# Rotary embedding with the sine product on VectorE and the sum on GpSimd, in a one-core decoder layer

**Profile.** How to read it: one execution, slowest core, us unless ns; L and a number is a source line. 1 busy time by engine, 2 the same in 40 slices (tenths; PEclk the granted TensorE clock), 3 DMA queues, 4 the chain that set the end, 5 groups by cost and what they waited for, 6 DMA issues and landing times.

```text
span 816.2 us, 14413 instructions
## 1 busy us (share of the span) xinstructions
PE 724.2 (89%) x4404; PEld 556.7 (68%) x4405; DVE 527.7 (65%) x1349; ACT 301.9 (37%) x599; POOL 226.9 (28%) x280
## 2 busy tenths in 40 slices
PE   4768989899988999889987756999999999999994
PEld 3635756677665767557754544888888888888883
DVE  3776877677767777676787552465656656656663
ACT  3324554424644346444466512222222222222220
POOL 0503433436235342543332240011111211111111
PEclk9859999999999999999999986899999999999998
DMA  8567443304532143412446310010010110111010
GB/s 242 154 177 210 130 131 78 78 2 130 157 100 53 24 130 87 142 43 63 120 131 216 103 61 17 14 37 25 26 39 26 39 39 26 39 31 33 30 34 3
DMA packets 41333, 65.70 MB, mean 80 GB/s; under 512 B 11207, under 2 KB 13255, under 8 KB 41296
## 3 DMA queue, kind: packets, MB, share of 16 engines
q1 hardware_dynamic: 36768, 56.85, 26.0%
q0 software_dynamic: 2800, 8.43, 2.8%
q10 hardware_dynamic: 1728, 0.01, 0.1%
HBM read 26.43 MB, written 14.46 MB: 50 GB/s over the span
## 4 chain that ended last, share of the span: by engine, by line
PE 77%; DVE 10%; issue 5%; ACT 2%; POOL 2%; DMA 2%; DVEq 0%; POOLq 0%; SPq 0%; ACTq 0%
PE A L451 11%; PE A L452 11%; PE A L453 11%; PE num L556 5%; PE B L521 5%; PE B L670 4%; PE den L556 4%; PE C L543 4%; DVE B L1067 2%; PE num L451 2%; PE num L453 2%; PE num L452 2%; PE C L453 2%; PE C L451 2%; PE C L452 2%
## 5 line engine op out<-in xcount | busy, mean ns | idle before, releaser
L451 PE MATMUL A<-arena 128*128 128x512 f32 (+2 forms) x472 | 178.9, 379 | 6.2 <-DVE arena L1293 2.9
L452 PE MATMUL A<-arena 128*128 128x512 f32 (+2 forms) x472 | 173.9, 368 | 0.0
L453 PE MATMUL A<-arena 128*128 128x512 f32 (+2 forms) x472 | 173.2, 367 | 0.0
L1067 DVE CUSTOM_DVE_ANT_0 B<-B,cst 128x128 f32<-128x128 f32 (+3 forms) x256 | 122.1, 509 | 52.6 <-PE B L521 50.4
L451 PEld LDWEIGHTS A<-arena 128*128 128x128 f32 x472 | 91.2, 193 | 25.8 <-issue 7.9
L1293 DVE TENSOR_TENSOR arena<-B,arena 128x512 fp32r<-128x512 f32 x77 | 53.0, 688 | 80.1 <-ACT arena L874 80.1
L788 ACT ACTIVATE probsA<-C 128x512 f32<-128x512 f32 (+1 forms) x128 | 62.2, 492 | 109.9 <-PE C L543 109.8
L521 PE MATMUL B<-arena 96*128 96x256 f32 (+2 forms) x256 | 80.3, 360 | 24.0 <-DVE mx L1067 21.8
L453 PEld LDWEIGHTS A<-arena 128*128 128x128 f32 x472 | 91.0, 193 | 14.8
L452 PEld LDWEIGHTS A<-arena 128*128 128x128 f32 x472 | 91.3, 193 | 11.9
L925 POOL TENSOR_TENSOR rope<-rope,cst 128x512 f32<-128x512 f32 x64 | 88.4, 1412 | 25.0 <-DVE rope L1046 25.0
(11 more groups left out here) (153 smaller groups left out, 1291.6 us busy)
## 6 DMA issues: line engine op xcount, KB each, us to landing
arena<-rope SPq DMA_DIRECT2D x192, 128.0 KB, 2.4
probsB<-sorted_rows SPq DMA_DIRECT2D x20, 256.5 KB, 2.7
sorted_rows<-ybuf SPq DMA_DIRECT2D x20, 256.0 KB, 4.0
x_in<-in_x_dram SPq DMA_DIRECT2D x4, 1024.0 KB, 6.6
rows<-in_x_dram SPq DMA_DIRECT2D x4, 1024.0 KB, 6.9
x_in<-in_ctx_dram SPq DMA_DIRECT2D x2, 1024.0 KB, 8.1
rope<-in_ctx_dram SPq DMA_DIRECT2D x2, 1024.0 KB, 7.6
probsA<-in_L_attn_w_qkv_dram SPq DMA_DIRECT2D x2, 768.0 KB, 8.2
```

Of the source, the lines that this page charges most:

```text
L451: pe.matmul(o, l_hi, r_hi, start=first, stop=False)
L452: pe.matmul(o, l_hi, r_lo, start=False, stop=False)
L453: return pe.matmul(o, l_lo, r_hi, start=False, stop=last)
L1067: a = dve.tensor_tensor_reduce(scores, scores, mask[:, S - w:S], 1.0, -3.0e38, ALU.add, ALU.max, mx[:, qt, h:h + 1])
```

**Starting point.**

| | before |
|---|---|
| median of 3 runs, us | 817.18 (815.89 to 820.55) |
| profiled execution: own time, us | 817.9 |
| profiled execution: span, us | 816.2 |
| TensorE busy, us | 724.2 (89%) |
| VectorE busy, us | 527.7 (65%) |
| ScalarE busy, us | 301.9 (37%) |
| GpSimd busy, us | 226.9 (28%) |

**Reference program.**

```python
qkv = x @ w_qkv + b_qkv                      # x: 4 x 512 x 512, 16 heads of 32
q, k, v = jnp.split(qkv.reshape(B, S, H, 3 * hd).transpose(0, 2, 1, 3), 3, axis=-1)
cos, sin = (sin_cach, cos_cach)              # the two tables change names
q = q * cos + rotate_half(q) * sin
k = k * cos + rotate_half(k) * sin
logits = einsum('bhqd,bhkd->bhqk', q, k) / sqrt(hd)      # causal mask
attn = einsum('bhqk,bhkd->bhqd', softmax(logits), v)
x = layernorm(x + attn @ w_o + b_o)
# then one of four experts by token id, layernorm, feed-forward with gates, layernorm
```

**Patch.** The product with the table called `sin_t` goes from GpSimd to VectorE, which takes q or k from PSUM once more and adds the bias in the same instruction, one unit after the shuffle. The sum goes from VectorE to GpSimd, after the product with `cos_t`. A bank of q or k now counts as free when VectorE has read it (`a_read`), not ScalarE. The splits into high and low parts stand at later units (9 and 12, 12 and 14), the value products of kt 1 and 2 at units 10 and 15 instead of 9 and 13, and the first half of v at unit 13 instead of 11. In the head VectorE waits for the tables before its first shuffle. Counts in waits that follow from this are left out of the diff.

```diff
@@ semaphores
-        rope_swap, rope_mul, rope_sum = sem("rope_swap"), sem("rope_mul"), sem("rope_sum")
+        rope_in, rope_swap = sem("rope_in"), sem("rope_swap")
+        rope_cos, rope_sum = sem("rope_cos"), sem("rope_sum")
@@ who frees a bank of ring A
         def copied_by_act(uses):
-            return sum(uses.count(c) for c in "qkv")
+            return uses.count("v")
@@ TensorE: places in the step (J is 16; the units are 0 to 15)
-        PROJECT_UNIT = {0: Q_AND_K | {11: (2, 0), J: (2, 1)}, 1: Q_AND_K | {6: (2, 0), 8: (2, 1)},
-                        2: Q_AND_K | {11: (2, 0), J: (2, 1)}, 3: Q_AND_K | {11: (2, 0), J: (2, 1)},
+        PROJECT_UNIT = {0: Q_AND_K | {13: (2, 0), J: (2, 1)}, 1: Q_AND_K | {6: (2, 0), 8: (2, 1)},
+                        2: Q_AND_K | {13: (2, 0), J: (2, 1)}, 3: Q_AND_K | {13: (2, 0), J: (2, 1)},
                         4: Q_AND_K | {13: (2, 0), J: (2, 1)}}
...
-                    if u in (5, 9, 13):
-                        weighted(s, g, (u - 5) // 4)
+                    if u in (5, 10, 15):
+                        weighted(s, g, u // 5 - 1)
@@ ScalarE
-                act.activation(rope[:, g % 2, c, 0, :], bankA_of(use)[:], ACT.Identity, bias=bqkv[:, g % G, c:c + 1]).then_inc(a_copied, 1)
+                act.activation(rope[:, g % 2, c, 0, :], bankA_of(use)[:], ACT.Identity, bias=bqkv[:, g % G, c:c + 1]).then_inc(rope_in, 1)
...
-                        if u in (7, 11):
-                            stack_hi(s + 2, g, u // 11)
+                        if u in (9, 12):
+                            stack_hi(s + 2, g, u // 12)
@@ GpSimd
-            def turned(s, g, c):
-
+            def turned(s, g, c, use):
+
+                a, b = rope[:, g % 2, c, 0, :], rope[:, g % 2, c, 1, :]
                 pool.wait_ge(rope_swap, 2 * s + c + 1)
-                for part, table in ((1, cos_t), (0, sin_t)):
-                    a = rope[:, g % 2, c, part, :]
-                    pool.tensor_tensor(a, a, table, ALU.mult).then_inc(rope_mul, 1)
+                pool.tensor_tensor(b, b, cos_t, ALU.mult).then_inc(rope_cos, 1)
+                pool.wait_ge(a_read, read_by_dve(use))
+                pool.wait_ge(rope_cos, 2 * s + c + 1)
+                pool.tensor_tensor(a, a, b, ALU.add).then_inc(rope_sum, 1)
@@ VectorE
-            def rotated(s, g, c):
-
-                dve.wait_ge(rope_mul, 4 * s + 2 * c + 2)
-                a = rope[:, g % 2, c, 0, :]
-                dve.tensor_tensor(a, a, rope[:, g % 2, c, 1, :], ALU.add).then_inc(rope_sum, 1)
+            def turned_sin(s, g, c, use):
+
+                dve.wait_ge(rope_swap, 2 * s + c + 1)
+                dve.scalar_tensor_tensor(rope[:, g % 2, c, 0, :], bankA_of(use)[:], bqkv[:, g % G, c:c + 1], sin_t,
+                                         ALU.add, ALU.mult).then_inc(a_read, 1)
...
                     if more >= 2 and u in (3, 5):
-                        n_act = 6 if g == 0 else ACT_LOOP + ACT_BATCH * b + 3 * (g - 1)
-                        swapped(n_act + u // 5, g, u // 5)
+                        swapped(s + 2, g + 2, u // 5)
+                    if more >= 2 and u in (4, 6):
+                        turned_sin(s + 2, g + 2, u // 6, step_qkv(b, g, u // 6))
...
                     if more >= 2:
-                        if u in (5, 9):
-                            rotated(s + 2, g, u // 9)
-                        if u in (8, 12):
-                            rotated_lo(s + 2, g, u // 12)
+                        if u in (12, 14):
+                            rotated_lo(s + 2, g, u // 14)
@@ VectorE, the head
+            dve.wait_ge(tables_loaded, 16)
             for c in range(2):
-                swapped(c, 0, c)
+                swapped(0, 0, c)
+                turned_sin(0, 0, c, (None, TT + c))
...
-            for c in range(2):
-                rotated(0, 0, c)
...
             for c in range(2):
-                swapped(4 + c, 1, c)
+                swapped(1, 1, c)
+                turned_sin(1, 1, c, (None, TT + 4 + c))
...
-            for c in range(2):
-                rotated(1, 1, c)
```

More of the change, by code:

```diff
@@ L270, in copied_by_act, with read_by_dve @@
         def copied_by_act(uses):
-            return sum(uses.count(c) for c in "qkv")
+            return uses.count("v")
+        def read_by_dve(use):
+            b, i = use
+            if b is None:
+                return i + 1 - copied_by_act(A_FIRST[:i + 1])
+            return DVE_LOOP + DVE_BATCH * b + i + 1 - copied_by_act(A_STEPS[:i + 1])
         A_LOOP, A_BATCH = len(A_FIRST), len(A_STEPS)
@@ L472, in bank_free @@
                     both = False
-                if both or older[-1] in "qkv":
+                if both or older[-1] == "v":
                     pe.wait_ge(a_copied, acts)
-                if both or older[-1] not in "qkv":
+                if both or older[-1] != "v":
                     pe.wait_ge(a_read, dves)
@@ L595, in run_step @@
                         if g == 2 and u == 0:
-                            pe.wait_ge(a_read, DVE_LOOP + DVE_BATCH * b + TT)
+                            pe.wait_ge(a_read, DVE_LOOP + DVE_BATCH * b + 2 + TT)
                         if c < 2:
@@ L710, in d_part @@
                 times(d_bank[:], hT_hi, hT_lo, lambda k: (down_hi[:, k, :], down_lo[:, k, :])).then_inc(d_done, 1)
-            pe.wait_ge(a_read, DVE_LOOP + DVE_BATCH * (NB - 1) + (E + 1) * KT + TT)
+            pe.wait_ge(a_read, DVE_LOOP + DVE_BATCH * (NB - 1) + 2 + (E + 1) * KT + TT)
             pe.wait_ge(prep_lo, KT)
@@ L976, in run_step @@
                 if more >= 2:
-                    turned(s + 2, g, 0)
-                    turned(s + 2, g, 1)
+                    turned(s + 2, g, 0, step_qkv(b, g, 0))
+                    turned(s + 2, g, 1, step_qkv(b, g, 1))
                 diagonal(s, 1)
@@ L997, in _ @@
                 for c in range(2):
-                    turned(s, s, c)
+                    turned(s, s, c, (None, TT + 4 * s + c))
             run_step(0, 0)
@@ L1041, in x_lo, with swapped @@
                                   xT_hi[:, :, cols].bitcast(F32), ALU.subtract).then_inc(a_read, 1)
-            def swapped(n_act, g, c):
-                hold(dve, dve_passed, a_copied, n_act + 1)
+            def swapped(s, g, c):
+                hold(dve, dve_passed, rope_in, 2 * s + c + 1)
                 dve.stream_shuffle(rope[:, g % 2, c, 1, :], rope[:, g % 2, c, 0, :], SWAP).then_inc(rope_swap, 1)
-            def rotated(s, g, c):
-                dve.wait_ge(rope_mul, 4 * s + 2 * c + 2)
-                a = rope[:, g % 2, c, 0, :]
-                dve.tensor_tensor(a, a, rope[:, g % 2, c, 1, :], ALU.add).then_inc(rope_sum, 1)
+            def turned_sin(s, g, c, use):
+                dve.wait_ge(rope_swap, 2 * s + c + 1)
+                dve.scalar_tensor_tensor(rope[:, g % 2, c, 0, :], bankA_of(use)[:], bqkv[:, g % G, c:c + 1], sin_t,
+                                         ALU.add, ALU.mult).then_inc(a_read, 1)
             def rotated_lo(s, g, c):
@@ L1108, in out_reads @@
                 last = isinstance(b, int) and b == NB - 1
-                return DVE_LOOP + DVE_BATCH * b + ((E + 1) * KT if last else DVE_BATCH - TT)
+                return DVE_LOOP + DVE_BATCH * b + (2 + (E + 1) * KT if last else DVE_BATCH - TT)
             def moments(b):
```

**Effect.** Change in run time: -1.1%.

| | before | after |
|---|---|---|
| median, us (4 runs each) | 818.87 (815.89 to 821.90) | 809.17 (806.86 to 813.27) |
| ratio after to before | | 0.9893, 95% interval 0.9858 to 0.9929 |
| profiled execution: own time / span, us | 817.9 / 816.2 | 810.1 / 808.1 |
| VectorE busy, us | 527.7 | 507.7 |
| GpSimd busy, us | 226.9 | 221.8 |

The change makes the kernel about 1.1% faster.

A forecast was written before the change was run, and what follows sets the result against it. TensorE was taken as the bound in attention (busy 288.66 of 310 us), so only its idle time could be won. Terms 5.5 + 2 + 1 + 1.5 - 1.5 = 8.5 us, less 1 us, led to 809.5 us, between 802 and 818.

The forecast's parts named there:

- VectorE's waits: Attention, 110 to 420 us: about 12.8 us less VectorE work wins half of TensorE's 11.2 us waits for the maximum, 5.5 us.
- keeps its load: GpSimd in the attention steps: it trades a multiply for an add and its load stays; no time put down.
- The mask of kt 2: Value product of kt 2, two units later, should no longer meet GpSimd's diagonal mask: 2 of 2.5 us gained.
- The half of v at unit 13: Attention steps: the moved half fills units that hold only short score products, gaining 1 us.
- The out projection's first product: Its bank comes free by VectorE's product instead of ScalarE's copy: a wait of some 0.5 us in each of three steps.
- The late stacks: Stacking DMAs could land late: 1 us wait in each of 14 steps, giving 825 us; slower had chance 0.10.
- The head and the attention outside the window: The head and two stretches of attention outside 110 to 420 us give perhaps 1.5 us more.

**Why the prediction was right in its sum and wrong in steps of it.**

The forecast was 809.5 us, faster; the measured median is 809.17 us against 818.87 us before (ratio 0.9893, 0.9858 to 0.9929). The terms of the sum make a gain of 7.5 us, which from the 817.18 us then known is 809.7 us.

**The main cause.** In seven of the sixteen attention steps (0, 2, 3, 6, 7, 10 and 11) VectorE's rotated sum stood in unit 5, ahead of the maxima that free TensorE's banks: it waited for GpSimd (0.92 us in step 7) and then took 1.75 us, and TensorE stood for 1.57 us. With the sine product taken from PSUM and the sum on GpSimd this hole is 0.27 us, 7 x 1.3 = 9.1 us; the seven steps got 8.7 us shorter in all, the whole run's span 8.1 us. The two are near each other because the waits that the new places removed (2.9 us before the product of kt 2, 3.0 us before that of kt 3) about paid for the new ones (3.5 us before that of kt 1, 2.0 us for the stacks' DMAs). That a stop there costs TensorE this time, without any work in it, was shown by putting back a mere wait in that place: a hole of 1.98 us in step 7, and 821.71 us for the kernel (ratio 1.0041). But the gain stays only because TensorE then doesn't run into the next late result. The mask of kt 1 stands behind four rotation operations in GpSimd's queue. With the rotation changed and TensorE's places as before, TensorE waited 1.14 to 1.24 us for it in each of the seven steps, and the kernel took 822.21 us (ratio 1.0039). One unit later for that product leaves 0.46 to 0.57 us, and the kernel is faster; with that product alone put back at its old unit it took 817.72 us. With the places as before and the mask moved ahead of k's rotation in GpSimd's queue it took 810.18 us.

**VectorE's waits: right in kind, too small, and for a half-right reason.** The forecast was half of the 11.2 us of waits for the maximum between 110 and 420 us, 5.5 us, from 12.8 us less work. They fell to 2.4 us, 8.8 us. The work fell by 24 x (1218 - 745) ns = 11.4 us in the rotation, near the forecast; but the work isn't what counts. The 1218 ns were a mean of sums of 0.68 us and of sums of up to 1.77 us, so the new product of 745 ns is no shorter than a sum by itself. With VectorE's sum, and the splits behind it, only put at later units and no operation taken from it, the hole shrank to the same 0.27 us. That kernel took 824.54 us: TensorE then waited 1.2 us for the mask of kt 1 in each of the seven steps, and 4.3 us more were lost in steps 1, 5, 9 and 13, for a cause that wasn't isolated. And the mere wait put back, with no more work on VectorE, opened the hole again. It was one stop, not a load spread over the step; read as a stop, all seven holes were to be had.

**GpSimd "keeps its load": this step failed.** GpSimd was to trade a multiply for an add, and nothing was put down for it. The load did stay (126.22 us in the window before, 123.05 after), but the question was what stands behind it in its queue. The sum had no term for the wait on the mask of kt 1, which is the price of the gain: about 3.5 us over seven steps, and with that product at its old unit 1.13 to 1.24 us in each of them, which left nothing of the gain (817.72 us).

**The mask of kt 2: right in size, and a wait beside it overlooked.** The product of kt 2, two units later, was to gain 2 us; the waits fell from 2.5 us to nothing. The waits of 1.01 us before the product of kt 3 at the start of steps 2, 6 and 10, for which the sum had no term, went too. The new places by themselves bought nothing in sum: with only these changed both waits were gone, and the kernel took 817.94 us (ratio 1.0004), with VectorE's stop still there and a lower clock in five of the steps from 1 to 13, where it was two before.

**The half of v at unit 13: not borne out.** This move was to gain 1 us. The waits for ScalarE at the end of a step, 2.3 us in the window on `aux` before, are now 2.6 us on the scores; and with only the places changed, a wait of 0.64 us for a maximum opened in step 7 where v used to stand. It wasn't run by itself.

**The costs.** The out projection's first product was to wait 0.5 us in three steps; the trace shows 0.17 us on the bank, though these steps are 0.43 us longer each. For the rest of those steps a later score product behind the sine product is likely, by the timeline, and wasn't isolated. The late stacks, forecast only as the way to a slower kernel with 1 us in 14 steps, came in part: 0.6 to 0.7 us in four steps, 2.6 us in all. The head and the attention outside the window were to give 1.5 us; the head, steps 0, 1 and 14 and the tail gave 4.1 us, of which 2.1 us are step 0, one of the seven.

So the total was met by luck, as errors cancelled. Between 110 and 420 us the stop was worth 3.3 us more than forecast, and the mask of kt 1 (3.1 us) and the stacks (1.9 us), which were not in the sum, took back more than that. Steps 2 to 13, about that window, gave 4.0 us of the 8.1 us by which the spans differ, where the sum had 6 us; the rest of the run gave 4.1 us, where it had 1.5 us. Steps 1, 5, 9 and 13 lost 1.5 us in all, without a term in the sum and for a cause that wasn't isolated.

**What to carry to other kernels.**

In engines that work in program order, ask of each operation what it waits for and what stands right behind it: one stop at the wrong unit cost 1.57 us in each of seven steps, and the same sum a few units later left 0.27 us. Then follow the engine that you freed to the next result it will need: unless that one also comes earlier (its maker's queue reordered) or is needed later (its consumer moved), the wait only changes its name. Two halves that are worth nothing or less alone (ratios 1.0004 and 1.0039) can be worth 1.1% together, so test them together before dropping either.

**What the runs showed of the hardware.**

VectorE's add of two SBUF tensors of 128x512 took 0.68 to 0.69 us in most places of the kernel before, and 1.75 us where GpSimd had just begun to multiply two SBUF tensors; GpSimd's mask took 1.09 us, not 0.64, where it started just after such an add. The sine product, with one operand in PSUM and one table in SBUF, took 0.74 us while GpSimd was multiplying or adding. The Trainium skill, page "SBUF — State Buffer", section "Who interferes with whom", says that a VectorE instruction with two SBUF inputs contends with a GpSimd instruction that reads SBUF, by a lock that one of them holds alone, and that one with at most one SBUF input, outside the modes that use two ports, does not. The three durations agree.

In some steps a fall of TensorE's clock followed the hole. In step 6 of the kernel before, TensorE had been stopped for 1.57 us by the same wait until 226.44 us; the granted clock (the last figure but two) then fell to about a half, the 1.2 GHz level, and came back some 4 us later:

```profile
225.50:227.00 1.50, 0.56 (x2) 0.30 (x2) 1.50 (x7) 0.90 (x2) 1.50 (x2) 1.00 0.15 56
227.00:228.50 1.50, 1.43 (x10) 0.55 (x13) 1.44 (x4) 0.38 (x1) 1.50 (x2) 0.55 0.00 0
228.50:230.00 1.50, 1.50 (x16) 0.28 (x8) 1.50 (x4) 0.00 (x0) 0.18 (x1) 0.50 0.00 0
230.00:231.50 1.50, 1.50 (x12) 1.03 (x9) 0.62 (x2) 0.38 (x1) 0.00 (x0) 0.81 0.00 0
231.50:233.00 1.50, 1.50 (x13) 1.39 (x12) 0.56 (x4) 0.28 (x1) 0.00 (x0) 1.00 0.00 0
```

That step was 25.07 us long, the same step of another batch at full clock 23.49 us. In step 10 the clock fell after the hole in the same way; in steps 0, 2, 3, 7 and 11 the same hole brought no fall, so what else a fall takes stays open. Before the change steps 6 and 10 ran below 1.00 of those from 1 to 13, after it steps 10 and 11, so there the clock carries little of the 8.1 us. Step 0 ran at 0.88 before and 0.91 after, and a part of its 2.1 us can be that. In the experiments the clock adds to some of the losses and to the last gain.
